# Key stores and the first key stack moved up in the DMA queue, the residual copy moved to ScalarE, and a new step order

**Trace summary.** How to read it: one execution, slowest core, us unless ns; L and a number is a source line. 1 busy time by engine, 2 the same in 40 slices (tenths; PEclk the granted TensorE clock), 3 DMA queues, 4 the chain that set the end, 5 groups by cost and what they waited for, 6 DMA issues and landing times.

```text
span 832.1 us, 15641 instructions
## 1 busy us (share of the span) xinstructions
PE 606.6 (73%) x4747; PEld 435.6 (52%) x4747; DVE 430.9 (52%) x1126; ACT 285.8 (34%) x659; POOL 243.7 (29%) x332
## 2 busy tenths in 40 slices
PE   1663999369898596688866279985669997545993
PEld 0331446136666264588854147872247665334992
DVE  1663878346663553344460635645546562658443
ACT  1441422104555130243321026762115545210661
POOL 4846242120004206161536101102220000445352
PEclk9975999769997769698998589997769999758897
DMA  9991523674444001215211000002755420003114
GB/s 281 278 243 50 161 75 109 174 213 103 104 116 190 14 1 44 86 39 155 78 45 51 1 1 1 1 2 60 200 147 122 116 66 2 1 16 101 32 35 122
DMA packets 87487, 75.64 MB, mean 91 GB/s; under 512 B 10456, under 2 KB 80752, under 8 KB 84512
## 3 DMA queue, kind: packets, MB, share of 16 engines
q1 hardware_dynamic: 82688, 66.87, 29.8%
q0 software_dynamic: 3296, 6.79, 2.7%
q10 hardware_dynamic: 1440, 1.19, 0.5%
HBM read 41.59 MB, written 32.98 MB: 90 GB/s over the span
## 4 chain that ended last, share of the span: by engine, by line
PE 45%; issue 15%; DVE 9%; DMA 8%; POOL 4%; ACT 3%; SPq 3%; another core or an unknown queue 2%; DVEq 1%; ACTq 0%; POOLq 0%
PE ps L2103 5%; PE ps L1942 4%; PE ps L1694 4%; DMA q_scr<-parts 3%; PE ps L1926 3%; PE ps L1908 2%; PE ps L1658 2%; PE ps L2115 2%; SPq L414 2%; PE ps L2206 2%; POOL xs_scr L734 2%; PE ps L1842 2%; PE ps L1904 2%; PE ps L2218 2%
## 5 line engine op out<-in xcount | busy, mean ns | idle before, releaser
L1293 DVE TENSOR_REDUCE negm<-ps 128x4 f32<-128x512 f32 x128 | 84.9, 688 | 62.9 <-PE ps L1908 61.0
L906 ACT ACTIVATE wa<-ps 128x1024 f32<-128x1024 f32 x64 | 65.5, 1023 | 95.2 <-PE ps L1926 91.2
L2103 PE MATMUL ps<-nT,f 128*128 128x128 f32 x368 | 53.6, 293 | 9.5 <-DVE wb L1483 5.1
L1766 PE MATMUL ps<-identb 128*128 128x512 bf16 x108 | 40.2, 430 | 20.1 <-issue 18.1
L2103 PEld LDWEIGHTS ps<-nT,f 128*128 128x128 f32 x368 | 48.6, 206 | 11.9 <-DVE wb L1483 6.5
L693 POOL DMA_INDIRECT x_scr<-y_tok,selT x32 | 31.6, 988 | 54.2 <-DVEq L1439 23.6
L1942 PE MATMUL ps<-wa,f 128*32 128x128 f32 x1024 | 42.2, 289 | 5.5 <-ACT wa L906 4.7
L1908 PE MATMUL ps<-stack 75*128 75x128 bf16 x384 | 40.0, 230 | 0.0
L1908 PEld LDWEIGHTS ps<-stack 75*128 75x128 bf16 x384 | 31.8, 103 | 13.8 <-issue 3.5
L1926 PE MATMUL ps<-stack 75*128 75x128 bf16 x384 | 35.5, 234 | 4.0 <-DMA stack<-mT 4.0
L739 POOL DMA_INDIRECT y_scr<-f,stack x23 | 25.9, 1127 | 31.8 <-DVE f L1633 22.6
(11 more groups left out here) (376 smaller groups left out, 1475.0 us busy)
## 6 DMA issues: line engine op xcount, KB each, us to landing
k_scr<-parts SPq DMA_DIRECT2D x48, 192.0 KB, 3.0
q_scr<-parts SPq DMA_DIRECT2D x48, 192.0 KB, 3.9
stack<-k_scr SPq DMA_DIRECT2D x12, 600.0 KB, 7.2
stack<-q_scr SPq DMA_DIRECT2D x12, 600.0 KB, 5.3
w_w<-in_w SPq DMA_DIRECT2D x2, 2048.0 KB
x_scr<-sel SPq DMA_DIRECT2D x2, 1472.0 KB, 9.9
x_scr<-stack SPq DMA_DIRECT2D x10, 256.0 KB, 5.0
wb<-q_scr SPq DMA_DIRECT2D x4, 600.0 KB, 5.1
```

The lines of the kernel that those rows point to most:

```text
L906: link.release(act.activation(wa[:, u % 2, :], BF[u % 2], ACT.Exp, scale=SCALE), hWA.filled, hWA.at(stage, n * 4 + u), hB.freed)
L1293: v.tensor_reduce(negm[:, g4 * 4:g4 * 4 + 4, j], A[u % 2].rearrange("p (h k) -> p h k", h=4), AX.X, ALU.max, negate=True).then_inc(hA.free ...
L1766: mm(bank, identb[:, :], identb[:, :].unsqueeze(1).broadcast_to([128, 4, S]), start=True, stop=True)
L2103: last = mm(A[x % 2][:, c * S:(c + 1) * S], gu_of[x % NGU][:, c * S:(c + 1) * S], nT[:, k % 2, q * S:(q + 1) * S], start=True, stop=True)
```

**Starting point.**

| what | value |
|---|---|
| time, median of 3 runs | 828.52 us (828.33 to 831.48) |
| the profiled execution | 834.15 us, span 832.1 us |
| PE busy | 606.6 us (73%) |
| DVE busy | 430.9 us (52%) |
| ACT busy | 285.8 us (34%) |
| POOL busy | 243.7 us (29%) |
| DMA | 75.64 MB, mean 91 GB/s |

**Reference program.**

```python
x = x + _L0_attn_ref(_layernorm(x, axis=-1), ...)          # layer 1
x = x + _L0_xattn_ref(_layernorm(x, axis=-1), ctx_1024, ctx_1024, mask, ...)   # layer 2
# layer 1
xn = _rmsnorm(x, g_sio)
h = h_inner + h_cross                # a scan over the tokens, from xn
x = x + _linear(h, w_y, b_y) * _silu(_linear(xn, w_yact, b_yact))
xn2 = _rmsnorm(x, g_ffn)
hid = _linear(xn2, w_fc, b_fc) * _silu(_linear(xn2, w_fcact, b_fcact))
return x + _linear(hid, w_out, b_out)
# layer 2
kh = _apply_rope(k @ Wk + bk);  vh = v @ Wv + bv;  qh = _apply_rope(q @ Wq + bq)
scores = qh kh^T / sqrt(8), masked;  attn = softmax(scores);  out = (attn vh) @ Wo + bo
```

**Modification.** The stores of the key parts (`ctx_stores(0)` to `ctx_stores(3)`) are interleaved with the fills: the first block goes ahead of all of them, the second behind the constant rows and the row ids, the third ahead of the zero fills of `x0_scr`, the last behind those. The zero fill of `xs_scr` moves to the routed stage after the first attention. The load of the first key stack needs only `ctr.3` of TensorE in place of the last value products; the second stack's load stands behind the first queries' loads. The step `xhat` (x minus mean, times rstd) moves from GpSimd to ScalarE as an activation with scale and bias; GpSimd computes the bias, minus mean times rstd. Waits for weights move from the start of the engines' programs to the steps that use them, and two small broadcast loads (`bv0`, `thr`) move to later groups. All four step lists are new; GpSimd's is shown, of the others the first lines.

```diff
+        from_mean = wsum
...
-        spread = [[(bv0, "bv0"), (thr, "thr")], [], [], [(bv1, "bv1"), (rbias, "rbias")]]
+        spread = [[], [], [(bv0, "bv0")], [(bv1, "bv1"), (rbias, "rbias"), (thr, "thr")]]
...
-            def first_keys(a):
-
-                for h in hP:
+            def first_keys(a, n):
+
+                for h in hP if n == 0 else []:
                     sp.wait_ge(h.freed, h.free("qp%d" % a, 0))
                 if a == 0:
-                    sp.wait_ge(pe_front, after("ctr.3", "v0.3", "v2.3"))
+                    sp.wait_ge(pe_front, after("v0.3", "v2.3") if n else after("ctr.3"))
...
-                for n in range(2):
-                    src = k_scr[a][n:n + 1].rearrange("o (x h) t -> (o x) (h t)", h=H)
-                    sp.dma_start(kflat[n][0:NROW], src).then_inc(stack_loaded[n], 16)
+                src = k_scr[a][n:n + 1].rearrange("o (x h) t -> (o x) (h t)", h=H)
+                sp.dma_start(kflat[n][0:NROW], src).then_inc(stack_loaded[n], 16)
...
             def routed_transfers():
 
+                sp.dma_start(xs_scr[:, 0:D].rearrange("(r p) d -> p r d", p=S),
+                             sel[:, :].unsqueeze(1).broadcast_to([128, NT0, D])).then_inc(zero_stored, 16)
...
-                first_keys(a)
+                first_keys(a, 0)
+                if a == 2:
+                    first_keys(a, 1)
                 store_pair(stage, 0, queries, keys, range(1))
                 sp.wait_ge(hP[0].freed, hP[0].free(stage, 1))
                 first_queries(a, 0)
                 first_queries(a, 1)
+                if a == 0:
+                    first_keys(a, 1)
                 store_pair(stage, 0, queries, keys, range(1, 2))
...
+            ctx_stores = lambda n: store_pair("ctx", n // 2, [], [k_scr[0], k_scr[2]], range(n % 2, n % 2 + 1))
+            ctx_stores(0)
             sp.wait_ge(one_rows, 1)
...
+            sp.dma_start(xs_scr[:, D:ROW].rearrange("(r p) d -> p r d", p=S), no_id).then_inc(zero_stored, 16)
+            ctx_stores(1)
+            ctx_stores(2)
             for h in range(2):
                 sp.dma_start(x0_scr[h].rearrange("(r p) d -> p r d", p=S),
                              sel[:, :].unsqueeze(1).broadcast_to([128, NT0, D])).then_inc(zero0_stored, 16)
-            sp.dma_start(xs_scr[:, 0:D].rearrange("(r p) d -> p r d", p=S),
-                         sel[:, :].unsqueeze(1).broadcast_to([128, NT0, D])).then_inc(zero_stored, 16)
-            sp.dma_start(xs_scr[:, D:ROW].rearrange("(r p) d -> p r d", p=S), no_id).then_inc(zero_stored, 16)
-            for i in range(NPAIR):
-                store_pair("ctx", i, [], [k_scr[0], k_scr[2]])
+            ctx_stores(3)
...
-                elif kind == "xhat":
-                    for tok in range(n * GB, (n + 1) * GB):
-                        last = g.tensor_scalar(y_tok[:, tok, :], x_tok[:, tok, :], mv[:, tok, 0:1], rstd[:, tok:tok + 1],
-                                               ALU.subtract, ALU.mult)
-                    link(last)
+                    if kind == "rstd":
+                        link(g.tensor_tensor(ps_a[:, :], mv[:, q4, 0], rstd[:, q4], ALU.mult))
+                        link(g.tensor_scalar(from_mean[:, q4], ps_a[:, :], -1.0, None, ALU.mult))
...
-            act.wait_ge(consts_ready, 2)
-            act.wait_ge(w_loaded[0], W_LOADS[0])
-            act.wait_ge(w_loaded[1], W_LOADS[1])
...
+                elif kind == "xhat":
+                    act.wait_ge(pool_front, after("rstd.%d" % n))
+                    for tok in range(n * GB, (n + 1) * GB):
+                        last = act.activation(y_tok[:, tok, :], x_tok[:, tok, :], ACT.Identity, scale=rstd[:, tok:tok + 1],
+                                              bias=from_mean[:, tok:tok + 1])
+                    last.then_inc(act_front, 1)
...
-            v.wait_ge(consts_ready, 1)
-            v.wait_ge(w_loaded[0], W_LOADS[0])
             for s in FRONT["DVE"]:
...
     "PE": """
-            ctr.0 k2.0 str.0 ks.0 k.0 ctr.1 z.0 ya.0 str.1 k2.1 str.2 z.1 dt.0 ya.1 ctr.2 ctr.3 dt.1 z.2 wy.0
+            ctr.0 str.0 k2.0 k.0 z.0 dt.0 ks.0 ctr.1 ya.0 v2.0 v0.0 str.1 k.1 k2.1 wy.0 z.1 ctr.2 ctr.3 sbk.0
...
-            fbk.3 v0.3 q.2 v2.0 qs.2 v2.1 v2.2 v2.3 qtr.3 q.3 qs.3
+            fbk.3 v2.3 v0.1 q.2 v0.2 qs.2 v0.3 qtr.3 q.3 qs.3
...
     "POOL": """
-            late.0 rr.0 rstd.0 rr.1 xhat.0 rr.2 rstd.1 k2split.0 xhat.1 rstd.2 rr.3 xhat.2 k2split.1 xadd.0
-            rstd.3 r2.0 xhat.3 xadd.1 r2.1 xadd.2 r2.2 xadd.3 r2.3 rq.0 k2split.2 k2split.3 rq.1 rq.2 qsplit.1
-            rq.3 qsplit.3
+            rr.0 late.0 rr.1 rstd.0 rr.2 k2split.0 rstd.1 rr.3 rstd.2 r2.0 rstd.3 k2split.1 xadd.0 xadd.1 xadd.2
+            r2.1 k2split.2 r2.2 xadd.3 r2.3 rq.0 k2split.3 rq.1 rq.2 qsplit.1 rq.3 qsplit.3
```

More of the change, by code:

```diff
@@ L560, in _ @@
             g.sem_inc(consts_ready, 1)
[L561 to L565, removed]
             def late_constants():
+                g.wait_ge(w_loaded[1], W_LOADS[1])
+                link(g.tensor_scalar(negbdt[:, :], col["b_dt"], -1.0, None, ALU.mult))
                 g.iota(rev[:, :], [[-1, E1]], base=E1, channel_multiplier=0, allow_small_or_imprecise_dtypes=True)
@@ L667, in _ @@
             attention(0)
+            g.wait_ge(w_loaded[3], W_LOADS[3])
+            link(g.tensor_scalar(negthr[:, :], thr[:, :], -1.0, None, ALU.mult))
             g.wait_ge(hP[0].freed, hP[0].free("ac0", 0))
@@ L779, in front_step @@
                 elif kind == "snT":
+                    act.wait_ge(w_loaded[1], W_LOADS[1])
                     act.wait_ge(pe_front, after("str.%d" % n))
@@ L788, in front_step @@
                     act.activation(wa[:, s, 0:BT], front_bank("z.%d" % n), ACT.Sigmoid, bias=col["b_z"]).then_inc(act_front, 1)
+                elif kind == "xhat":
[4 more added lines that the diff above has]
+                    last.then_inc(act_front, 1)
                 elif kind == "gdt":
+                    act.wait_ge(consts_ready, 2)
                     act.wait_ge(pe_front, after("dt.%d" % n))
@@ L1137, in front_step @@
                     v.wait_ge(pe_front, after("sbk.%d" % n))
-                    v.wait_ge(pool_front, after("xhat.%d" % n))
+                    v.wait_ge(act_front, after("xhat.%d" % n))
                     v.tensor_tensor(y_b, y_b, U, ALU.add).then_inc(dve_front, 1)
@@ L1156, in front_step @@
                         v.wait_ge(dve_front, after("ksplit.%d" % (n - 1)))
+                    v.wait_ge(w_loaded[0], W_LOADS[0])
+                    v.wait_ge(w_loaded[1], W_LOADS[1])
                     rope(front_bank(("ks.%d" if q else "k.%d") % n), q, 0, "bk0s" if q else "bk0", "sin" if q else "cos")\
@@ L1163, in front_step @@
                 elif kind == "v0c":
+                    v.wait_ge(w_loaded[2], W_LOADS[2])
                     v.wait_ge(pe_front, after("v0.%d" % n))
@@ L1188, in front_step @@
                     split(v, link, "qp0", 0, n // 2, True, dve_front)
-            v.wait_ge(consts_ready, 1)
-            v.wait_ge(w_loaded[0], W_LOADS[0])
             for s in FRONT["DVE"]:
-                if s == "sout.0":
+                if s == "scan.0":
                     v.wait_ge(w_loaded[1], W_LOADS[1])
@@ L1351, in _ @@
             v.wait_ge(w_loaded[3], W_LOADS[3])
-            v.wait_ge(consts_ready, 3)
+            v.wait_ge(consts_ready, 2)
             attention(0)
@@ L2012, in _ @@
             pe.wait_ge(w_loaded[3], W_LOADS[3])
-            pe.wait_ge(consts_ready, 3)
+            pe.wait_ge(consts_ready, 2)
             attention(0)
@@ L2235 @@
-            fa2.3 fa1.3 fa3.3 fc1.3 fc3.3 fc2.3 fbk.2 wo0.3 q.1 wo1.3 qs.1 v0.0 wo2.3 v0.1 wo3.3 v0.2 qtr.2
-            fbk.3 v0.3 q.2 v2.0 qs.2 v2.1 v2.2 v2.3 qtr.3 q.3 qs.3
+            ctr.0 str.0 k2.0 k.0 z.0 dt.0 ks.0 ctr.1 ya.0 v2.0 v0.0 str.1 k.1 k2.1 wy.0 z.1 ctr.2 ctr.3 sbk.0
+            str.2 str.3 dt.1 ya.1 z.2 ya.2 dt.2 ks.1 k2.2 wy.1 ftr.0 z.3 dt.3 fa0.0 fa1.0 wy.2 fc0.0 fa2.0 ya.3
+            fc2.0 sbk.1 fc1.0 k.2 sbk.2 wo0.0 fa3.0 ks.2 fc3.0 k2.3 wo1.0 wy.3 wo2.0 ftr.1 wo3.0 sbk.3 fa1.1
@@ L2237 @@
+            fa0.1 fa2.1 fc0.1 fc2.1 fc1.1 wo0.1 fa3.1 fbk.0 fc3.1 ftr.2 k.3 wo1.1 fa1.2 wo2.1 fa0.2 wo3.1 fc0.2
+            fc1.2 fbk.1 ks.3 fa2.2 wo0.2 fc2.2 fa3.2 ftr.3 fc3.2 wo1.2 fa1.3 fa0.3 qtr.0 fc1.3 fc0.3 wo2.2 q.0
+            wo3.2 qs.0 fa2.3 fbk.2 fc2.3 wo0.3 fa3.3 qtr.1 fc3.3 wo1.3 q.1 wo2.3 qs.1 v2.1 wo3.3 v2.2 qtr.2
+            fbk.3 v2.3 v0.1 q.2 v0.2 qs.2 v0.3 qtr.3 q.3 qs.3
        """.split(),
     "ACT": """
-            cnT.0 k2c.0 snT.0 cnT.1 gz.0 snT.1 gya.0 snT.2 gz.1 gdt.0 gya.1 k2c.1 cnT.2 cnT.3 gdt.1 gz.2 gya.2
@@ L2240 @@
-            gdt.2 snT.3 sq.0 gz.3 gya.3 sq.1 fnT.0 gdt.3 silu0.0 silu1.0 silu2.0 sq.2 silu3.0 fnT.1 silu1.1 fo.0
-            silu0.1 sq.3 fnT.2 silu3.1 silu2.1 silu1.2 k2c.2 silu0.2 fo.1 fnT.3 k2c.3 silu3.2 silu2.2 qnT.0
-            silu0.3 qnT.1 fo.2 silu2.3 silu1.3 silu3.3 fo.3 qnT.2 v2c.0 v2c.1 v2c.2 v2c.3 qnT.3
```

(19 more changed lines are left out.)

**Forecast.** The prediction took the front to be bound by three hand-overs that hold TensorE up, not by one engine's work. Gains of 13 + 5 + 11 = 29 us gave 799 us, with a range of 784 to 817 us.

**Outcome.** The kernel now needs 4.9% less time.

| | median | lowest to highest |
|---|---|---|
| kernel before, 10 runs beside it | 829.47 us | 827.02 to 835.66 us |
| changed kernel, 10 runs | 789.1 us | 785.31 to 794.0 us |

The ratio is 0.9507, with a 95% interval of 0.9476 to 0.9539: the change takes 40.9 us off (0.0493 x 829.47). The profiled execution has a span of 788.2 us, 43.9 us less than before.

A forecast was written before the change was run, and what follows sets the result against it.

The forecast's parts named there:

- this chain: Front: TensorE waits for VectorE, it for GpSimd's scale factor, GpSimd for key stores issued behind zero fills; both links cut.
- The first step: Feed-forward part, TensorE's stop at 59 us: earlier key stores and scale factor save 13 of 17.6 us.
- smaller waits: Front, behind the 17.6 us stop: the new order will meet these, so only 13 us are counted.
- The second step: Start, first scan transposes: the 6.0 us wait for VectorE shrinks as statistics no longer wait for weights; 5 us.
- The third step: Hand-over to attention, TensorE idle 12.0 us: an earlier first key stack lets stores and loads run beside last products; 11 us.
- 13 + 5 + 11 = 29 us: Whole kernel: gains at the feed-forward stop, the start and the hand-over to the attention add up, giving 799 us.
- The work itself doesn't shrink: Front: the change shortens waits, not the engines' work; ScalarE, 34% busy, has room for the copies; no gain counted.
- The way to a slower time: Between second and last key stores: fills stop GpSimd or VectorE, 14.7 us twice, hand-over gain lost; about 840 us.
- the zero fill behind the first attention costs little: After the first attention: the zero fill moved there should cost little; no size given.

**Why the prediction was right, and where its sum was short.**

**The main cause.** The order of SyncE's queue: alone, in the kernel before, it brought 23.2 us of the 40.9. The larger part of this, 14.8 us, came with the key stores moved ahead of the zero fills (one of which went behind the first attention) and nothing else changed. GpSimd could not refill its half of the staging tile, from which the key parts are stored, until the first key stores out of it had landed, and SyncE issued those stores behind the fills; this held TensorE up for 17.6 us, and with the stores moved for 1.8 us. With everything else changed and the stores put back behind the fills the kernel took 21.4 us more than the changed kernel, and TensorE stopped for 22.8 us. The prediction named this chain and counted the order of GpSimd's list as its other link; the stores' place alone was enough to end the stop. The other 8.4 us of the queue's order (23.2 less 14.8, some 6 us either way) came with the early first key stack.

**The first step, the stop of 17.6 us, counted with 13 us.** Right for the old step lists (14.8 us measured), too small for the new ones (21.4 us). The stop ended some 10 us and 5 us after the stores had landed: GpSimd's split, which waits for them, began at 66.5 us before and at 68.6 us with the new lists and the stores put back, and TensorE went on at 76.9 and 73.4 us. A front that starts earlier and packs its work better reaches the stop sooner and loses more in it: TensorE came to it at about 59 us before and at 50.6 us (73.40 - 22.77) with the new lists and the stores put back. The prediction set 4.6 us aside for smaller waits behind it. With the stores moved alone, 15.8 us of TensorE's wait went and 14.8 us of time.

**The second step, the earlier start, counted with 5 us.** The waits named were the right ones, but the first scan transposes came 11.4 us earlier, not 6.0 us of wait less a little: ahead of the row with the wait of 6.0 us stood another of 4.2 us, the key product waiting for a ScalarE that waited for weights. With the late start put back into the changed kernel, the attention started 8.5 us later in the trace, and the timed difference was 5.3 us, with an interval of some 6 us either way. The 5 us fit the time; in the trace the term is rather small.

**The third step, the hand-over to the attention by an earlier first key stack, counted with 11 us.** Right: with the loads of both first key stacks put back behind the last value products the changed kernel took 10.6 us more, and TensorE idled 11.4 us before the attention and not 2.7 us. With the old lists the same move was worth 8.4 us. The trace shows a second part that the prediction didn't name. The last query split no longer waits for its half of the staging tile, so that the row maxima, which the second half of the attention's first step needs, go to the stack 12.8 us earlier (149.12 and 136.30 us) and not only the 8.9 us by which the scores start earlier (133.96 and 125.04 us).

**The step that failed is the sum**, "13 + 5 + 11 = 29 us". It treated the new step order as a source of "smaller waits" and gave it no gain of its own. The queue's order brought 23.2 us, where 24 us were counted for its two terms, and the start 5.3 us, where 5 us were counted. What the sum left out are the 12.4 us between two kernels with the new queue and the late start that differ in the new lists and the residual copy on ScalarE (some 6 us either way); they are the 12 us by which 29 us falls short of 40.9. In the traces these two put the last query projection 12.7 us earlier: TensorE was idle 6.0 us less up to there, and its same 328 matmuls kept it busy 6.6 us less, at a granted clock of 0.96 and not 0.93. Which of the lists and the copy did it was not shown. "The work itself doesn't shrink" held for the count of the matmuls and not for their time: from the kernel before to the changed one TensorE's busy time up to there went from 102.6 to 97.8 us (clock 0.90 and 0.96), and its idle time from 50.4 to 24.6 us. The prediction had named 17.6 and 6.0 us of those 50.4.

**The way to a slower time**, the fills stopping GpSimd or VectorE again between the second and last key stores, 14.7 us twice, showed only in a small form. With the stores moved alone VectorE waited 4.0 us for the last key stores, behind the fills; GpSimd's wait of 6.2 us was for stores issued ahead of them. In the changed kernel no engine waited behind the fills: the one wait for key stores that was left, 2.3 us of GpSimd, ended at 65.1 us, and the fills were issued at 79.54 us. That the zero fill behind the first attention costs little was right (651.1 us before and 651.9 us after, from the first load of the row maxima to the end).

**What to carry to other kernels.**

Stores that free a staging buffer belong ahead of bulk fills in the queue that issues them: engines that run their lists in order pass such a wait on to whatever stands behind it. Moving one waiting step back in GpSimd's list, with the old order of the stores, gave 7.1 us, half of what the stores' place gave (14.8 us), and with all lists new the wait still reached TensorE, by another way. Gains along such a chain don't add up from their own waits: a stop that ends with a transfer swallows most of what is gained ahead of it (with the stores put back, a lead of 11.4 us at the first scan transposes was 3.5 us at the end of the stop). So take the stop away first and price the earlier work with it gone. When every step list is worked out anew, count all the idle time of the engine that the stage waits for, here 50.4 us of TensorE, not only the longest waits.

**What the runs showed of the hardware.**

A stop costs more than its idle time. Behind TensorE's stop of 17.6 us the kernel before ran with a granted clock of 0.58 from 77 to 84 us, a mix of the levels 1.2 and 2.4 GHz: a pair of 512-column products took 1.92 us and not 1.02. The fourteen matmuls from 76.87 us on took 6.4 us until the next row started at 83.31 us; at the pace of later rows (0.86 us a pair, 0.43 us for four transposes) they would have needed 3.4 us. By this estimate the stop cost 3.0 us on top. In the changed kernel TensorE doesn't stop there and has the full clock; TensorE alone from 48 to 77 us, busy time, clock, DMA share and GB/s:

```profile
48.00:77.00 29.00, 28.06 (x86) 1.00 0.52 126
```

In the kernel before, the same 29 us had a granted clock of 0.68, with 9.26 us busy. The Trainium skill, page "TensorE: Matmul & The Clock Gate", section "What's actually happening", says that an idle TensorE falls back to 1.2 GHz; the trace agrees, with 1.92 us a pair after the stop.

The fills held the queue up in the issue too. The fill of the row ids (46 KB) took 5.22 us to issue in the kernel before, behind three zero fills of 1472 KB each, and 1.43 us in the changed kernel, ahead of the zero fills. So the first key stores came to their issue only at 52.15 us before; with the stores moved and nothing else changed they were issued from 41.17 us on.

The residual copy is cheaper where it went: four 128x128 pieces took 1.65 us on ScalarE and 3.37 to 4.48 us on GpSimd.
